# A layer norm computed in 64-token pieces inside the state stage, and a weight rotation split around a chunk of sums

## The edit

The norm moves into the state stage and is done chunk by chunk. `ones`, `eps`, `xsp` and the small parameters are allocated and loaded there. TensorE's order becomes:

```diff
-            for c in range(CHUNKS):
-                turns(PHI, had2, wd_again, range(TURNED[c - 1] if c else 0, TURNED[c]))
...
+            def mean(c):
+                pe.wait_ge(regrouped, 8 * (c + 1))
+                pe.wait_ge(regrouped_act, 8 * (c + 1))
...
+                for k in range(KT):
+                    ins = nc.tensor.matmul(means[c % 2][:, 0:WIDE], ones_s[:, :], tokens_k(ht, k, c), start=k == 0, stop=k == KT - 1)
...
+            def variance(c):
+                pe.wait_ge(squared, c + 1)
...
+                for k in range(KT):
+                    ins = nc.tensor.matmul(variances[c % 2][:, 0:WIDE], ones_s[:, :], squares_of(c)[:, k, :], start=k == 0, stop=k == KT - 1)
...
+            sums(0)
+            turns(PHI, had2, wd_again, range(0, PHI // 2))
+            sums(1)
+            turns(PHI, had2, wd_again, range(PHI // 2, PHI))
+            mean(0)
+            sums(2)
+            variance(0)
+            mean(1)
+            sums(3)
+            variance(1)
+            mean(2)
+            mean(3)
+            variance(2)
+            variance(3)
```

Each chunk is now regrouped half by ScalarE and half by VectorE. ScalarE, after the rotation's evacuations:

```diff
-            for n in range(PHI + TURNED[0]):
+            for n in range(PHI + PHI // 2):
                 turned(n)
-            keep["split"](act, "hi")
-            act.wait_ge(summed, CHUNKS)
-            for q in range(2):
-                regroup(lambda dst, src: A(dst, src, ACT.Identity).then_inc(regrouped_last, 1), q, CHUNKS - 1)
+            regroup_half(0)
+            for n in range(PHI + PHI // 2, PHI + PHI):
+                turned(n)
+            regroup_half(1)
+            keep["split_dt_hi"](act)
+            keep["split_hi"](act, 0, 0)
+            square(0)
+            regroup_half(2)
+            root(0)
+            keep["split_hi"](act, 0, 1)
+            square(1)
+            high(0)
+            regroup_half(3)
+            root(1)
+            square(2)
+            high(1)
+            square(3)
+            root(2)
+            high(2)
+            root(3)
+            high(3)
```

VectorE does the centering, the reciprocal, the scaling and the low part of each chunk:

```diff
+            def center(c):
+                dve.wait_ge(mean_done, c + 1)
...
+                for b in range(NB):
+                    ins = TT(centered_of(c)[:, :, 64 * b:64 * b + 64].rearrange("p k (q j) -> p k q j", q=4),
...
+            def invert(c):
+                dve.wait_ge(root_done, c + 1)
+                nc.vector.reciprocal(root_of(c), root_of(c)).then_inc(inverted, 1)
...
+            regroup_half(0)
+            regroup_half(1)
+            center(0)
+            regroup_half(2)
+            center(1)
+            invert(0)
+            scale(0)
+            low(0)
+            regroup_half(3)
+            dve.wait_ge(low_done, 1)
+            center(2)
+            invert(1)
+            scale(1)
+            low(1)
+            dve.wait_ge(low_done, 2)
+            center(3)
+            invert(2)
+            scale(2)
+            low(2)
+            invert(3)
+            scale(3)
+            low(3)
```

GpSimd splits only chunk 0 of W_in in the state stage (before: chunks 0 and 1). In the second block the old norm is gone from all engines; ScalarE splits chunk 1 at its start and chunk 2 after the evacuations of B and C, GpSimd likewise, each one chunk later than before:

```diff
-            for b in range(NB):
-                act.wait_ge(centered, b + 1)
-                A(ln_sq[:, b, :, :], xc[:, b, :, :], ACT.Square).then_inc(squared_ln, 1)
...
-                    keep["split_hi"](act, 2, 0)
...
+            keep["split_hi"](act, 1, 0)
+            keep["split_hi"](act, 1, 1)
...
             evacuate_cb(1, 1)
+            keep["split_hi"](act, 2, 0)
             act.wait_ge(dt_ready, 2)
...
             silu_x(0)
+            keep["split_hi"](act, 2, 1)
```

More of the change, by code:

```diff
@@ L56 @@
 CJ = 64 // CHUNKS
-TURNED = (16, 16, 16, 16)
 CHUNKS_IN = 1 + GROUPS
@@ L127, in sem @@
             return ctx.enter_context(nc.semaphore("s_" + name))
+        xsp = keep["xsp"]
+        ones_s, eps_s = sb("ones", [P, P]), sb("eps", [P, 1])
         par = sb("par", [P, 4, HALF])
@@ L155, in state_block @@
         summed, cls_done, regrouped = sem("summed"), sem("cls_done"), sem("regrouped")
-        regrouped_last = sem("regrouped_last")
+        regrouped_act, small_in = sem("regrouped_act"), keep["small_in"]
+        consts, mean_done, centered, squared, var_done = (sem(x) for x in ("consts", "mean_done", "centered", "squared", "var_done"))
+        root_done, inverted, scaled, high_done, low_done = (sem(x) for x in ("root_done", "inverted", "scaled", "high_done", "low_done"))
         rotated, rot_out = sem("rotated"), sem("rot_out")
@@ L176, in in_sbuf, with flat, rows_of, first_of @@
             return er[:, e, :], ei[:, e, :]
+        WIDE = NB * 64
+        means = [x[:, :, :].rearrange("p n h -> p (n h)") for x in part]
+        variances = [x[:, :, :].rearrange("p n h -> p (n h)") for x in (e_mid, e_low)]
+        def flat(x):
+            return x[:, :, :].rearrange("p n h -> p (n h)")
+        def rows_of(buf):
+            return flat(buf)[:, 0:KT * WIDE].rearrange("p (k n) -> p k n", k=KT)
+        def first_of(buf):
+            return flat(buf)[:, KT * WIDE:KT * (WIDE + NB)].rearrange("p (k n) -> p k n", k=KT)
+        def centered_of(c):
+            return rows_of(pool_tmp[c % 2])
+        def squares_of(c):
+            return rows_of((tmp, er)[c % 2])
+        def root_of(c):
+            n = WIDE + NB if c == 0 else WIDE
+            return ei[:, 2 * (c % 2):2 * (c % 2) + 2, :].rearrange("p n h -> p (n h)")[:, 0:n]
+        def tokens_k(x, k, c):
+            return x[:, k, :, 1:L].rearrange("p b (q c j) -> p b q c j", q=4, c=CHUNKS)[:, :, :, c, :]
+        def tokens_all(x, c):
+            return x[:, :, :, 1:L].rearrange("p k b (q c j) -> p (k b) q c j", q=4, c=CHUNKS)[:, :, :, c, :]
+        def split_up(x):
+            return x[:, :, 0:WIDE].rearrange("p k (b q j) -> p (k b) q j", b=NB, q=4)
         def last_u(ch, TT, c, table, tmps):
@@ L208, in _ @@
                 sp.dma_start(wd_in[:, 4 * i:4 * i + 4, :], t["W_down"][:, 4 * i:4 * i + 4, :]).then_inc(wd_loaded[i], 16)
+            for dst, src in (("vb", "b_in"), ("vm", "mup"), ("cb", "conv_b"), ("dp", "D"), ("bo", "b_out"), ("nw", "norm_w"), ("dtv", "dt_vec"),
+                             ("ident", "ident")):
+                sp.dma_start(keep[dst][:, :], t[src]).then_inc(small_in, 16)
+            sp.dma_start(keep["cw"][:, :, :], t["conv_w"]).then_inc(small_in, 16)
             for phi in range(PHI):
@@ L235, in turns, with sums @@
                     nc.tensor.matmul(rot[n % 2][:, :], matrix[:, :], wd_in[:, n, :], start=True, stop=True).then_inc(rotated, 1)
-            pe.wait_ge(had_in, 32)
-            turns(0, had, wd_loaded, range(PHI))
-            for c in range(CHUNKS):
-                turns(PHI, had2, wd_again, range(TURNED[c - 1] if c else 0, TURNED[c]))
+            def sums(c):
                 pe.wait_ge(v_done[c], 1)
@@ L245, in _ @@
                 if c >= 2:
-                    pe.wait_ge(regrouped, 16 * (c - 1))
+                    pe.wait_ge(regrouped, 8 * (c - 1))
+                    pe.wait_ge(regrouped_act, 8 * (c - 1))
                 for j in range(CJ):
@@ L254, in _ @@
                 ins.then_inc(summed, 1)
+            def mean(c):
+                pe.wait_ge(regrouped, 8 * (c + 1))
+                pe.wait_ge(regrouped_act, 8 * (c + 1))
+                if c >= 2:
+                    pe.wait_ge(centered, c - 1)
+                else:
+                    pe.wait_ge(v_done[2], 1)
+                    pe.wait_ge(cls_done, 1)
+                    pe.wait_ge(consts, 2)
+                for k in range(KT):
+                    ins = nc.tensor.matmul(means[c % 2][:, 0:WIDE], ones_s[:, :], tokens_k(ht, k, c), start=k == 0, stop=k == KT - 1)
+                if c == 0:
+                    for k in range(KT):
+                        ins = nc.tensor.matmul(means[0][:, WIDE:WIDE + NB], ones_s[:, :], ht[:, k, :, 0], start=k == 0, stop=k == KT - 1)
+                ins.then_inc(mean_done, 1)
+            def variance(c):
+                pe.wait_ge(squared, c + 1)
+                if c >= 2:
+                    pe.wait_ge(root_done, c - 1)
+                for k in range(KT):
+                    ins = nc.tensor.matmul(variances[c % 2][:, 0:WIDE], ones_s[:, :], squares_of(c)[:, k, :], start=k == 0, stop=k == KT - 1)
+                if c == 0:
+                    for k in range(KT):
+                        ins = nc.tensor.matmul(variances[0][:, WIDE:WIDE + NB], ones_s[:, :], first_of(tmp)[:, k, :], start=k == 0, stop=k == KT - 1)
+                ins.then_inc(var_done, 1)
+            pe.wait_ge(had_in, 32)
+            turns(0, had, wd_loaded, range(PHI))
+            sums(0)
[12 more added lines that the diff above has]
+            variance(3)
         @block.scalar
@@ L258, in _ @@
             A = act.activation
+            act.wait_ge(consts, 2)
             act.wait_ge(par_in, 48)
@@ L271, in turned, with regroup_half, square, root @@
                 A(wd_out[:, i % RING_WD, n % 4, :], rot[n % 2][:, :], ACT.Identity).then_inc(rot_out, 1)
-            for n in range(PHI + TURNED[0]):
-                turned(n)
-            keep["split"](act, "hi")
-            act.wait_ge(summed, CHUNKS)
```

(102 more changed lines are left out.)

## The program it belongs to

```python
# token mixer: 512 values x 256 tokens per sequence, from a complex state space
dA = (1 + dtA / 2) / (1 - dtA / 2)
V = exp(log(dA)[:, :, None] * l)                 # powers of dA, l = 0..511
h = 2 * einsum('chn,hnl->chl', Ct, V).real       # "the sums"
h = concatenate([cls_tok, h], axis=1)            # L = 257 tokens of 512
# first layer norm: the one that the change moves
hn = (h - mean(h)) / sqrt(var(h) + 1e-5)
z, xBC, dt = split((hn @ W_in + b_in) * mup)     # first projection: dt, then B and C, then x, z
h = h + mamba2(z, xBC, dt) @ W_out + b_out       # conv, scan, gate, norm
# feed-forward with Walsh-Hadamard transforms; W_down is rotated in the kernel
h = h + ffn(layernorm(h))
```

## Baseline

| | us |
|---|---|
| median of 3 runs (498.96 to 502.64) | 502.59 |
| profiled execution | 499.8 |
| its span, slowest core | 498.3 |
| spans of the 8 cores | 487.4 to 498.3 |
| PE / PEld / DVE / ACT / POOL busy | 398.1 / 314.2 / 335.4 / 248.9 / 175.1 |

### One profiled run, no edit

One profiled execution on the slowest core, in us unless ns is written; L12 is line 12 of the kernel. 1 busy time (PEld: TensorE's weight loads), 2 busy tenths in 40 slices (PEclk: granted clock), 3 DMA queues, 4 the chain that ended last, 5 costly groups with the idle time before them and its releaser, 6 DMA issues.

```text
span 498.3 us, 11455 instructions; the slowest of 8 cores (487.4 to 498.3 us)
## 1 busy us (share of the span) xinstructions
PE 398.1 (80%) x4082; PEld 314.2 (63%) x4082; DVE 335.4 (67%) x728; ACT 248.9 (50%) x404; POOL 175.1 (35%) x171
## 2 busy tenths in 40 slices
PE   0944926336867889789879888979989999999997
PEld 0311325314745677667767776868868888888886
DVE  3899943666777979898898988444557566653010
ACT  1431660155845567888888777331156565552000
POOL 0799770004262345568487466250000000000000
PEclk9985975555978899999999999999999999999999
DMA  6989980062041263556653681570001344210000
GB/s 153 326 254 242 293 317 5 5 177 94 1 159 69 75 237 107 170 129 188 157 195 86 206 212 24 84 219 4 1 0 44 110 150 166 86 44 12 22 22 33
DMA packets 20920, 60.78 MB, mean 122 GB/s; under 512 B 3744, under 2 KB 9728, under 8 KB 18176
## 3 DMA queue, kind: packets, MB, share of 16 engines
q1 hardware_dynamic: 20864, 60.04, 40.2%
HBM read 50.48 MB, written 9.56 MB: 120 GB/s over the span
## 4 chain that ended last, share of the span: by engine, by line
PE 42%; DVE 18%; issue 8%; DMA 7%; ACT 3%; POOL 2%; DVEq 0%; SPq 0%; ACTq 0%; POOLq 0%
PE m_pi L735 11%; PE m_nb L735 10%; PE m_pg L735 10%; DMA m_rs<-scratch_rs 3%; DVE m_dec L1239 3%; DVE m_dec L1245 3%; PE m_py L735 3%; PE m_pt L735 2%; DMA m_dec<-scratch_decay 2%; DVE m_dec L1248 2%; PE m_py L819 2%; DVE m_xt L1231 2%; DMA scratch_rs<-m_sd 1%; POOL m_yg L1571 1%; DVE m_sd L1262 1%
## 5 line engine op out<-in xcount | busy, mean ns | idle before, releaser
L735 PE MATMUL m_pi<-m_xsp,w_hi 128*128 128x257 f16 x576 | 102.9, 283 | 3.5 <-ACT m_zs L1024 2.1
L735 PE MATMUL m_pi<-m_xsp,w_lo 128*128 128x257 f16 x288 | 81.5, 283 | 0.0
L735 PEld LDWEIGHTS m_pi<-m_xsp,w_hi 128*128 128x128 f16 x576 | 55.0, 101 | 17.9 <-issue 7.9
L235 PE MATMUL s_rot<-s_wd_in,s_had 128*128 128x512 f32 x64 | 34.2, 671 | 27.5 <-DMA s_wd_in<-scratch_turned 13.8
L448 POOL TENSOR_TENSOR w_lo<-w_st,w_hi 128x1024 f16<-128x1024 f32 x18 | 39.1, 2178 | 40.3 <-ACT w_st L443 40.3
L735 PE MATMUL m_nb<-m_xsp,w_hi 128*128 128x257 f16 x256 | 44.1, 273 | 1.2 <-ACT m_xs L1191 1.1
L735 PE MATMUL m_pg<-m_xsp,w_hi 128*128 128x257 f16 x256 | 44.1, 273 | 0.0
L235 PEld LDWEIGHTS s_rot<-s_wd_in,s_had 128*128 128x128 f32 x64 | 11.1, 208 | 49.8 <-issue 49.8
L819 PE MATMUL m_py<-m_dec,m_xt 128*64 128x257 f32 x128 | 22.0, 407 | 23.3 <-DVE m_dec L1248 23.3
L1239 DVE TENSOR_TENSOR_SCAN m_dec<-m_dec,m_nb 128x257 f32<-128x257 f32 x64 | 38.6, 666 | 0.0
L1518 DVE SCALAR_TENSOR_TENSOR m_xs<-m_pg,m_acc,m_xs 128x257 f32<-128x257 f32 x32 | 15.5, 485 | 32.9 <-PE m_pg L735 29.8
(11 more groups left out here) (327 smaller groups left out, 1064.7 us busy)
## 6 DMA issues: line engine op xcount, KB each, us to landing
m_dec<-scratch_decay SPq DMA_DIRECT2D x16, 772.0 KB, 5.9
w_st<-in_W_in SPq DMA_DIRECT2D x9, 1024.0 KB, 8.4
w_st<-in_W_ug SPq DMA_DIRECT2D x16, 512.0 KB, 5.6
s_wd_in<-in_W_down SPq DMA_DIRECT2D x4, 1024.0 KB, 12.8
scratch_turned<-s_wd_out SPq DMA_DIRECT2D x16, 256.0 KB, 6.1
s_wd_in<-scratch_turned SPq DMA_DIRECT2D x4, 1024.0 KB, 12.3
scratch_w_down<-s_wd_out SPq DMA_DIRECT2D x4, 1024.0 KB, 13.0
m_o_st<-in_W_out SPq DMA_DIRECT2D x8, 512.0 KB, 7.2
```

What stands on the lines that cost most here:

```text
L235: nc.tensor.matmul(rot[n % 2][:, :], matrix[:, :], wd_in[:, n, :], start=True, stop=True).then_inc(rotated, 1)
L735: ins = nc.tensor.matmul(dst, lhs, rhs, start=start and k == first and m == 0, stop=end and k == stop - 1 and m == 2)
```

## Measured

Run time went up by 1.1%.

The changed kernel takes 505.66 us in the median of nine runs; nine runs of the kernel before taken beside them have a median of 498.96 us. The ratio is 1.011, with a 95% interval of 1.0075 to 1.0146: 1.1% slower, where 499 us with a range up to 506 us and a small gain had been forecast. Single executions of either kernel that were disturbed (up to 524 us) count in the medians and are left out of the ratio, which is why it is not the quotient of the two.

A forecast was written before the change was run, and what follows sets the result against it. TensorE was taken to set the stage's pace, with the last sum near 95 us as before. A tail of 17 to 18 us instead of 21.9, less up to 1 us for weight splits, saved about 3.5: 499.0 us, between 492 and 506.

The forecast's parts named there:

- a small gain: Whole kernel: about 3.5 us saved net; faster by over 1% 0.38, within 1% 0.45, slower by over 1% 0.17.
- The last sum: End of the four chunks of sums on TensorE: expected near 95 us, as before.
- 5 to 8 us of hidden gaps: TensorE's sums: rotation between chunks may hide two or three gaps, some 5 to 8 us.
- Chunk 0 was to start at about 45.6 us: Start of the sums on TensorE: not before about 45.6 us, because GpSimd delivers its table then.
- Three small groups of mean and variance products: TensorE, ahead of the last chunk: three of eight small fp32 groups, together 3 to 5 us.
- The tail behind the last sum: From last sum to first projection: regrouping, VectorE's norm, block's end and table load, 17 to 18 us instead of 21.9.
- VectorE's norm: In the tail: two and a half chunks of norm in series on VectorE, about 13 us.
- the table load: End of the tail: counted with the block's end as 1 to 2 us after VectorE's norm.
- Moved weight splits: Weight splits moved behind the norm: give back up to 1 us of the saving.
- The strongest way to the other side: Gaps stay, second half of rotation at half clock: last sum 101, kernel 507 us; slower by over 1% 0.17.

## Looking back

### Why the prediction was wrong

The main cause of the 1.1% is the new order on TensorE: chunks 0 and 1 of the sums each stand ahead of a half of the rotation's second pass, where chunk 0 waits for a table and both run beside full transfer queues. With each of the two put behind its half pass and nothing else changed, the kernel took 1.0029 times the time before (1.0001 to 1.0057) instead of 1.011 (1.0075 to 1.0146). The new order of rotation without the moved norm took 1.0067, the moved norm without the new order 1.0029 (interval 0.9992 to 1.0065). The two parts sum to 1.0096, within the interval of the whole.

The measured 505.66 us lies just inside the forecast range of 492 to 506, but that is luck and a wide range: a saving of 3.5 us was forecast, and about 5.5 us were lost. The forecast of 499.0 was also counted from a time before of 502.59 us, the median of three runs; nine gave 498.96.

Point by point:

- **The last sum was to end near 95 us, as before.** This is the step that failed. It ended at 103.7 us in the mean over the cores, 10.1 us later than before (93.6): start 3.6 us later, mean and variance products 6.9 us more, rotation 1.1 us more, sums 1.3 us less (all rounded), and no change in idle time (16.7 us against 16.8). The term that was to pay for the products, 5 to 8 us of hidden gaps, measured nothing.
- **Chunk 0 was to start at about 45.6 us, when GpSimd delivers its table.** Wrong engine. Chunk 0 needs two tables, and VectorE finished the other one at 47.65 us (its last addition, started at 46.96, took 0.69 us); TensorE's first sum followed at 47.79 us, while in the kernel before the reloaded weights for rotation let it start at 44.57. The trace of before had both tables, GpSimd's done at 45.5 us and VectorE's at 47.8; the forecast used the first alone.
- **Rotation between the chunks was to hide two or three gaps, 5 to 8 us.** Two gaps went, five instead of seven, and nothing was gained, because a gap has no fixed size. Each is TensorE waiting for a 16 KB block of its own instructions, and ended 1.2 to 1.5 us after that block had landed. On the slowest core of the two kernels the gap took 1.1 to 2.6 us with empty queues; beside full ones it took 4.2 to 7.7 us, but only 0.8 us in one case where the block had started to come in during the products ahead of it. The forecast counted the gaps without their cause; the chunks of sums took 7.1 to 10.6 us before on the slowest core, and not the 6 to 8 that were read. The new order put chunk 0 beside the reload of rotated weights and chunk 1 beside the load of W_in and the store of rotated weights, so both had a long one (4.3 and 7.7 us on the slowest core). That the transfers set the size was shown by holding the loads and stores back until chunk 1 was done: the gap there fell to 1.7 to 2.5 us on all cores, and the next chunk's gaps grew.
- **Three small groups of mean and variance products ahead of the last chunk were to take 3 to 5 us.** They measured 6.9 us (7.2 with what overlaps other matmuls), partly at half clock. Yet they are not the main cause: with three quarters of them left out, 5.0 us less, the last sum moved by only 1.6 us and the kernel still took 1.010 times the time before. Idle time grew by 2.3 us and the sums by 1.1 us as they shrank: in part they fill time in which instructions are on their way.
- **The tail behind the last sum was to take 17 to 18 us instead of 21.9.** Right: from the end of the last sum to the first projection it was 17.2 us in the mean, 20.9 before. Its parts came out as well on the slowest core: regrouping 2.55 us, VectorE's norm 12.8 (107.27 to 120.06 us; "about 13" was forecast), 1.4 to the projection; only the table load that was counted among the last 1 to 2 us ran beside it (ScalarE, from 121.23 us). The 3.7 us saved are what the change had to offer, and the order spent more.
- **Moved weight splits were to give back up to 1 us.** Not settled: the projection started 6.4 us later and the mean span grew by 5.7 us, so 0.7 us less passed behind it, but that is one execution of each kernel.
- The strongest way to the other side was named as gaps that stay and rotation at half clock, with the last sum at 101 us and the kernel at 507 us. The idle time did stay, and the times came near; but rotation grew by only 1.1 us, and the late start and the products took its place.

What stays open: the late start and the long gap of chunk 1 come from the places of chunks 0 and 1 and went away together when both were moved, so the shares of start and idle time are known from the trace (2.6 and 3.8 us at the last sum) and not from separate timed runs. Holding the loads back moved the last sum by 3.2 us but no gain in the whole time could be measured (1.0136, from 1.0069 to 1.0202), and the reason is not known.

### What to carry to other kernels

Before a piece of work is moved ahead of another, look up when every one of its inputs is made, and by which engine; the last one sets the start. Gaps of an engine that no wait explains in a long unrolled stretch of short matmuls may be its own instructions coming in: look for a 16 KB packet of an instruction queue that lands just before the engine goes on. Their size followed the transfers beside them here, so a stretch moved beside a large load can lose by longer gaps what it wins by fewer. Work put between such bursts can be cheap: of 5.0 us of products taken out, 1.6 us were won at the last sum.

### What the runs showed of the hardware

A block of 16 KB of TensorE's instructions, 128 short matmuls and their weight loads, was used up in about 2 us at half clock, and TensorE went on 1.1 to 2.0 us after that with empty queues, in the kernel before. Products of two columns (the class token's mean and variance) took nearly as long as those of 64 times as many, as the timeline of the changed kernel shows:

```profile
85.54 1.06 PE L304 MATMUL s_part<-ht,s_ones 128*128 128x128 f32 x8
86.44 0.95 PE L307 MATMUL s_part<-ht,s_ones 128*128 128x2 f32 x8
93.81 2.07 PE L315 MATMUL s_e_mid<-s_tmp,s_ones 128*128 128x128 f32 x8
95.68 1.71 PE L318 MATMUL s_e_mid<-s_tmp,s_ones 128*128 128x2 f32 x8
```

Eight matmuls of 128 columns took 1.06 us, eight of 2 columns 0.95 us. The lower pair has the same shapes, after a gap of 2.6 us in which the granted clock fell from 1.00 (2.4 GHz) to 0.50 (1.2 GHz): it took about twice as long.
